# Attention in a fused two-layer kernel: value products behind every fourth score product, and the output turned in the bank of the other turns

## The chip, the cores and the metric

The program runs on one core of a Trainium2 chip. The metric is the device time of one execution in microseconds (us). The engines are TensorE (PE; its weight loads are PEld), VectorE (DVE), ScalarE (ACT), GpSimd (POOL) and SyncE (SP), which issues DMAs.

## The reference

Four sublayers run over 4 x 512 tokens of 256 channels: a selective scan, a mixture of experts, grouped-query attention and a second mixture of experts, each with layer norms and a residual. The change lies in the attention alone, which has 32 heads of 8 channels over 8 key-value heads (the code runs it over 4 batches of 512):

```
q, k = _apply_rope(q, k, s)
qg = q.reshape(b, N_KV, N_GROUPS, s, HEAD_DIM)
scores = jnp.einsum('bkgqd,bkld->bkgql', qg, k) * SCALE
attn = jax.nn.softmax(scores, axis=-1)
out = jnp.einsum('bkgql,bkld->bkgqd', attn, v)
```

## The kernel before

The attention is a chain of 32 steps (`NSTEPS`), one for each batch and key-value head, with four query heads in a step. Steps come in groups of three (`NU`): step `it` has the place `p = it % 3` in its group `grp`. A step's 512 x 512 scores of four heads are 16 blocks of 128 x 512 (`NX`), computed twice. In this text:

- S(c) is `scores` (L1745): queries in rows, for the row maxima. It uses PSUM banks 0 to 2 in turn; VectorE reduces each to a maximum (`maxima`, L1867), and S(c) waits for the maximum of S(c-3).
- T(n) is `transposed` (L1754): keys in rows, with the negated maxima multiplied in. It uses banks 3 to 5 in turn; ScalarE takes exp(n) of each into `probs` (L1844), and T(n) waits for exp(n-3).
- V(k) is `values` (L1765), the product of four blocks of `probs` with the values: four matmuls on 32 columns each, side by side, that the trace shows as eight. V adds up a whole group of three steps in bank 6, 32 rows per head.
- The turns (transposes through TensorE, four matmuls of 128 x 128 each) are Q (`queries`, L1712) of step `it + 2`, M (`with_max`, L1712) of step `it + 1`, K (`keys`, L1720) once a group and O (`output`, L1772) once a group. Q, M and K go into bank 7, from which ScalarE copies. O goes into bank 6.

All engines' orders are written by hand. The loop over n = 0 to 15 in `step` issues T(n), then with n < 8 S(8+n) of the next step, then S of the step after it by the table `EARLY` (S(0) and S(1) at n = 9, up to S(7) at n = 15), then what the `if` lines add: V(3) of the step before at n = 3, Q at n = 5, O at n = 7 of a first step (p = 0), V(0) at n = 10, M at n = 11, V(1) at n = 12, V(2) at n = 14, K at n = 15 of a first step.

A finished group leaves bank 6 thus: VectorE copies the sums to `oT` (`copy_out`, L1881), TensorE turns them (O) back into bank 6, and VectorE divides them by the row sums into `o` (`normalise`, L1886 and L1890). Only then may the next group's first V(0) begin in bank 6: `values` waits for `o_done` there. On VectorE `copy_out` stands among the maxima of the first step, behind that of S(12), and `normalise` behind `with_max` (L1873, L1875) of the same step. Each engine works its instructions off in this order. The first step and the last four are written out, and those between are nine passes of a loop of three.

Of the kernel before, what the change touches and what calls it, by code (L numbers as in the profile page):

```python
# [22 lines left out]
P = 128  # L23
# [15 lines left out]
SLOT = 32  # L39
# [30 lines left out]
def program(nc, a, out, ctx):  # L70
# [18 lines left out]
    ident = sb(ctx, "ident", [P, P])  # L89
# [1338 lines left out]
    NSTEPS = NB * NKV  # L1428
# [3 lines left out]
    with ExitStack() as s:  # L1432
# [183 lines left out]
        with ExitStack() as s0:  # L1616
# [19 lines left out]
            def all_steps(eng, step):  # L1636

                step(0, 0, 0)
                rounds = (NSTEPS - 3) // NU
                with eng.Fori(0, rounds) as r:  # L1640
                    for p in range(1, NU + 1):
                        step(r * NU + p, p % NU, r + p // NU)
                for it in range(rounds * NU + 1, NSTEPS):
                    step(it, it % NU, it // NU)

            def group_size(grp):
# [11 lines left out]
            with nc.Block() as block:  # L1658
# [44 lines left out]
                def _(eng):  # L1703
# [16 lines left out]
                            ins = pe.transpose(PS[0:NU * SLOT, 7, i * P:(i + 1) * P], Ks[:, i, :, :].rearrange("p j r -> p (j r)"), ident[:, :])  # L1720
                        ins.then_inc(k_ps.handle, 1)

                    def queries(it, p, grp_keys):
                        eng.wait_ge(rows_built.handle, rows_built.at(it + 1))
                        eng.wait_ge(k_ready.handle, k_ready.at(grp_keys + 1))
                        if not (isinstance(it, int) and it < 2):
                            eng.wait_ge(qm_ready.handle, qm_ready.at(it - 1 + C_qm))
                        else:
                            eng.wait_ge(q_ready.handle, q_ready.at(it))
                        turn(Qs, p, q_ps)  # L1730
# [26 lines left out]
                    def values(it, p, k, grp):  # L1757
                        eng.wait_ge(p_ready.handle, p_ready.at(NX * it + GQ * (k + 1) + C_p))
                        if k == 0:
                            eng.wait_ge(v_built.handle, v_built.at(it + 1))  # L1760
                            if p == 0:
                                eng.wait_ge(o_done.handle, o_done.at(grp + C_o))
                        last = p == NU - 1 or (isinstance(it, int) and it == NSTEPS - 1)
                        for h in range(GQ):
                            ins = pe.matmul(PS[h * SLOT:(h + 1) * SLOT, 6, :], Vs[:, p, k, :], PT[:, (TB * p + k) % PB_, h, :],  # L1765
                                            start=k == 0 and p == 0, stop=k == TB - 1 and last, tile_position=(0, h * SLOT))
                        ins.then_inc(pv_done.handle, 1)

                    def output(grp):
                        eng.wait_ge(pv_copied.handle, pv_copied.at(grp + 1))  # L1770
                        for i in range(TB):
                            ins = pe.transpose(PS[:, 6, i * P:(i + 1) * P], OT[:, i * P:(i + 1) * P], ident[:, :])  # L1772
                        ins.then_inc(o_ps.handle, 1)

                    def step(it, p, grp):

                        p1, p2, before = (p + 1) % NU, (p + 2) % NU, (p - 1) % NU
                        next1, next2 = exists(it, 1), exists(it, 2)
                        for n in range(NX):
                            transposed(it, p, n)  # L1780
                            if next1 and n < NX // 2:

                                for c in (2 * n, 2 * n + 1) if isinstance(it, int) and it == 0 else (NX // 2 + n,):
                                    scores(it + 1, p1, c, grp + (p + 1) // NU)
                            if next2:
                                for c in EARLY.get(n, ()):
                                    scores(it + 2, p2, c, grp + (p + 2) // NU)
                            if n == 3 and exists(it, -1):
                                values(it - 1, before, TB - 1, grp)
                            if n == 5 and next2:  # L1790
                                queries(it + 2, p2, grp + 1 if p > 0 and group_exists(grp + 1) else grp)
                            if n == 7 and exists(it, -1) and p == 0:
                                output(grp - 1)
                            if n == 10:
                                values(it, p, 0, grp)
                            if n == 11 and next1:
                                with_max(it + 1, p1)
                            if n == 12:
                                values(it, p, 1, grp)
                            if n == 14:  # L1800
                                values(it, p, 2, grp)
                            if n == NX - 1 and p == 0 and group_exists(grp + 1):
                                keys(grp + 1, it + 1 if next1 else None)

                    keys(0, None)
                    queries(0, 0, 0)
# [3 lines left out]
                    with_max(0, 0)  # L1810
                    all_steps(eng, step)
                    values(NSTEPS - 1, (NSTEPS - 1) % NU, TB - 1, 0)
                    output((NSTEPS - 1) // NU)

                @block.scalar
# [45 lines left out]
                def _(eng):  # L1861
# [20 lines left out]

                    def normalise(grp, first, count=NU):
                        eng.wait_ge(o_ps.handle, o_ps.at(grp + 1 + C_ops))
                        out_ = PS[:, 6, :].rearrange("p (n r) -> p n r", r=SLOT)[:, :, 0:count * VW].rearrange("p n (j d) -> p j n d", d=VW)
                        dve.reciprocal(rec[:, 0:count, :], out_[:, :, :, HD]).then_inc(rec_ready.handle, 1)  # L1886
                        eng.wait_ge(rec_ready.handle, rec_ready.at(grp + 1))
                        for j in range(count):
                            to = O[:, :, first + j, :] if isinstance(first, int) else O[:, :, bass.ds(first + j, 1), :].rearrange("p i s n -> p (i s) n")
                            ins = dve.tensor_tensor(to.rearrange("p i (h d) -> p i h d", d=HD), out_[:, j, :, 0:HD].rearrange("p (i h) d -> p i h d", h=GQ),  # L1890
                                                    rec[:, j, :].rearrange("p (i h) -> p i h", h=GQ).unsqueeze(3).to_broadcast([P, TB, GQ, HD]), ALU.mult)
                        ins.then_inc(o_done.handle, 1)

                    def step(it, p, grp):
                        p1, p2 = (p + 1) % NU, (p + 2) % NU
                        for c in range(NX // 2, NX):
                            if exists(it, 1):
                                maxima(it + 1, p1, c)
                            if c == NX // 2 + 4 and exists(it, -1) and p == 0:
                                copy_out(grp - 1, it)  # L1900
                        if exists(it, 1):
                            with_max(it + 1, p1)
                        if exists(it, -1) and p == 0:
                            normalise(grp - 1, it - NU)
                        if exists(it, 2):
                            for c in range(NX // 2):
                                maxima(it + 2, p2, c)

                    for c in range(NX):
                        maxima(0, 0, c)  # L1910
# [170 lines left out]
```

## Time and profile before

| | |
|---|---|
| three runs | 1380.43, 1381.85, 1387.42 us; median 1381.85 us |
| profiled execution | 1385.52 us, span 1383.4 us |
| busy share of the span | PE 75%, PEld 45%, DVE 71%, ACT 52%, POOL 31% |
| granted clock over the span | 0.874 of full |
| largest group | maxima L1867: 512 of 684 ns |
| next groups | exp L1844: 512 of 602 ns; T L1754: 512 of 445 ns; S L1745: 512 of 412 ns; V L1765: 1024 of 607 ns |

Times of the trace are counted from the start of the span. The attention's steps lie at about 642 to 1100 us of it. Matmuls overlap in their pipeline, so the length of a matmul's row is more than it adds; what it adds is read from start to start. A granted clock of 1.00 is 2.4 GHz and 0.5 is 1.2 GHz. The steps written here as p = 0, 1 and 2 at 816.00, 831.20 and 802.56 us are one group's period as an example.

### The profile page before, as it was taken

How to read it: one execution, taken by the hardware profiler on the slowest of the kernel's cores; microseconds unless marked ns; L12 is line 12 of the kernel's file. 1: busy time of each engine (PE TensorE's matmuls, PEld its weight loads, DVE VectorE, ACT ScalarE, POOL GpSimd, SP SyncE). 2: the span in 40 equal slices, each digit the busy share in tenths (PEclk: the TensorE clock that was granted, in tenths of full speed). 3: DMA queues.
4: the chain of work that ended last, by engine and by line, in shares of the span. 5: the costliest groups of instructions: out<-in, count | busy, mean ns of one | idle time of the engine just before them, and what ended most of it. 6: DMA issues, size and time to landing. Idle time of an engine off the chain costs nothing. (4 is left out here: it accounts for less than half of the span.)

```text
span 1383.4 us, 19876 instructions
## 1 busy us (share of the span) xinstructions
PE 1032.3 (75%) x5294; PEld 620.3 (45%) x5294; DVE 976.1 (71%) x1944; ACT 723.5 (52%) x1456; POOL 432.8 (31%) x503
## 2 busy tenths in 40 slices
PE   5488878754789950357999999999999845988830
PEld 2122222222678840254555545455555333777720
DVE  4899999977855538546787877777787257835646
ACT  5766545447334422422766767667667576334422
POOL 0176666652054437050101010101100071034444
PEclk9799999995779985576999999999999966989975
DMA  2030000033023353032000000000000101024424
GB/s 77 24 66 1 0 0 0 0 90 121 1 62 122 122 170 88 1 101 59 22 17 15 23 15 23 15 23 15 16 22 16 53 20 61 1 66 130 129 92 126
DMA packets 60513, 69.39 MB, mean 50 GB/s; under 512 B 9708, under 2 KB 50274, under 8 KB 60450
## 3 DMA queue, kind: packets, MB, share of 16 engines
q1 hardware_dynamic: 51570, 47.57, 11.9%
q0 software_dynamic: 7584, 20.72, 5.1%
q8 instruction: 32, 0.52, 0.2%
q10 hardware_dynamic: 1296, 0.31, 0.1%
q14 instruction: 31, 0.25, 0.1%
HBM read 39.48 MB, written 20.71 MB: 44 GB/s over the span
## 5 line engine op out<-in xcount | busy, mean ns | idle before, releaser
L1867 DVE TENSOR_REDUCE mx<-PS 128x1 f32<-128x512 f32 x512 | 326.5, 684 | 117.0 <-PE PS L1745 114.3
L1844 ACT ACTIVATE probs<-PS 128x512 f32<-128x512 f32 x512 | 277.9, 602 | 133.2 <-PE PS L1754 129.9
L1754 PE MATMUL PS<-qT_max,kT 128*128 128x512 f32 x512 | 224.6, 445 | 2.9 <-ACT qT_max L1834 0.7
L1745 PE MATMUL PS<-kT,qT 128*128 128x512 f32 x512 | 197.4, 412 | 16.8 <-issue 16.5
L804 POOL TENSOR_TENSOR hC<-h,Cb 128x1024 f32<-128x1024 f32 x64 | 150.6, 2353 | 73.6 <-DVE h L781 72.4
L1754 PEld LDWEIGHTS PS<-qT_max,kT 128*128 128x128 f32 x512 | 96.1, 189 | 134.9 <-ACT probs L1844 114.7
L1765 PE MATMUL PS<-probs,v_rows 128*32 128x512 f32 x1024 | 137.1, 607 | 13.8 <-DVE o L1890 13.2
L673 PE MATMUL PS<-hC,ident 128*128 128x512 f32 x256 | 129.2, 628 | 22.4 <-POOL hC L804 21.9
L781 DVE TENSOR_TENSOR_SCAN h<-dA,PS 128x1024 f32<-128x1024 f32 x64 | 145.5, 2275 | 0.0
L1745 PEld LDWEIGHTS PS<-kT,qT 128*128 128x128 f32 x512 | 98.6, 194 | 40.1 <-issue 16.8
L185 PE MATMUL PS<-ident,YN 128*128 128x128 f32 x96 | 26.0, 448 | 115.5 <-ACT YN L255 115.5
L1484 POOL MEMSET q_rows<- 128x32 f32 x30 | 3.9, 128 | 345.6 <-PE PS L1712 345.6
L735 ACT ACTIVATE dA<-dtT,Aneg 128x511 f32<-128x511 f32 (+1 forms) x128 | 83.8, 711 | 32.9 <-DVE h L781 32.8
L770 DVE TENSOR_TENSOR PS<-PS,uT 128x1024 f32<-128x1024 f32 x64 | 78.9, 1232 | 9.8 <-PE PS L657 6.1
L1128 POOL DMA_INDIRECT xg_silu<-xs_silu,gidx_silu x47 | 51.6, 1098 | 100.9 <-PE PS L977 51.5
L673 PEld LDWEIGHTS PS<-hC,ident 128*128 128x128 f32 x256 | 45.8, 195 | 78.8 <-POOL hC L804 43.5
L1128 POOL DMA_INDIRECT xg_gelu<-xs_gelu,gidx_gelu x47 | 44.5, 947 | 105.9 <-PE PS L977 56.8
L185 PEld LDWEIGHTS PS<-ident,YN 128*128 128x128 f32 x96 | 13.9, 203 | 127.1 <-ACT YN L255 127.1
L657 PE MATMUL PS<-bc_stack,sel 96*128 (+1 forms) x128 | 40.9, 403 | 28.6 <-DVEq L761 16.1
L721 ACT ACTIVATE Cb<-PS 128x512 f32<-128x512 f32 x64 | 37.7, 590 | 29.4 <-PE PS L664 29.4
L235 ACT ACTIVATE mv<-mv 128x4 f32<-128x4 f32 x16 | 3.1, 203 | 82.0 <-DVE mv L133 82.0
L1765 PEld LDWEIGHTS PS<-probs,v_rows 128*32 128x32 f32 x1024 | 20.5, 108 | 56.9 <-ACT probs L1844 43.8
(372 smaller groups left out, 2110.9 us busy)
## 6 DMA issues: line engine op xcount, KB each, us to landing
kT<-k_turned SPq DMA_DIRECT2D x128, 64.0 KB, 2.0
ys_silu<-ty_silu SPq DMA_DIRECT2D x47, 128.0 KB, 1.7
ys_gelu<-ty_gelu SPq DMA_DIRECT2D x47, 128.0 KB, 1.7
w_lo_raw<-in_L_ffn_w SPq DMA_DIRECT2D x1, 2816.0 KB
w_lo_raw<-in_L_ffn_w SPq DMA_DIRECT2D x2, 1408.0 KB, 8.0
X<-in_L_attn_x SPq DMA_DIRECT2D x4, 512.0 KB, 6.6
x_silu<-X SPq DMA_DIRECT2D x1, 2048.0 KB, 7.5
xs_silu<-YN SPq DMA_DIRECT2D x1, 2048.0 KB, 7.5
```

The source lines that it names most:

```text
L657: ins = pe.matmul(PB[:, n, :], sel[:, GN * (u % NPAIR) + n, :], stack[:, tok], start=True, stop=True)
L673: ins = pe.matmul(PY, ident[:, :], hC[:, u % 4, n, :], start=(g == 0 and n == 0), stop=(g == NPAIR - 1 and n == GN - 1))
L735: ins = act.activation(dA[:, u % 4, n, 1:L], dtT[:, k, tok1], ACT.Exp, scale=Aneg[:, k, g * GN + n:g * GN + n + 1])
L770: dve.tensor_tensor(PD[:, u % 2, :, :], PB, uT[:, u // NPAIR, tok].unsqueeze(1).to_broadcast([P, GN, L]), ALU.mult)\
L781: dve.tensor_tensor_scan(h[:, u % 2, :, :].rearrange("p n l -> p (n l)"), dA[:, u % 4, :, :].rearrange("p n l -> p (n l)"), PD[:, u % 2, : ...
L804: pool.tensor_tensor(hC[:, u % 4, :, :], h[:, u % 2, :, :], Cb[:, g, :, :], ALU.mult)\
L1128: pool.indirect_dma_start(out=XG[:, g % 4, :], out_offset=None, in_=xs[:, :], in_offset=bass.IndirectOffsetOnAxis(ap=gidx[:, g:g + 1], axi ...
L1745: pe.matmul(PS[:, (NX * p + c) % MB, :], QT[:, p, i * P:(i + 1) * P], KT[:, p, h, :], start=True, stop=True).then_inc(s_ps.handle, 1)
L1754: pe.matmul(PS[:, SB0 + (NX * p + n) % SB, :], KT[:, p, h, k * P:(k + 1) * P], QM[:, p, :], start=True, stop=True)\
L1765: ins = pe.matmul(PS[h * SLOT:(h + 1) * SLOT, 6, :], Vs[:, p, k, :], PT[:, (TB * p + k) % PB_, h, :], start=k == 0 and p == 0, stop=k == T ...
L1844: act.activation(PT[:, (TB * p + k) % PB_, h, :], PS[:, SB0 + (NX * p + n) % SB, :], ACT.Exp, scale=float(HD) ** -0.5).then_inc(p_ready.ha ...
L1867: dve.tensor_reduce(mx[:, p, c:c + 1], PS[:, (NX * p + c) % MB, :], AX.X, ALU.max).then_inc(max_done.handle, 1)
```

## The change

V stands at n = 3, 7, 11 and 15: V(0) goes from n = 10 to 7, V(1) from 12 to 11, V(2) from 14 to 15. M, at n = 11, now follows V(1) instead of S(3), and K at n = 15 follows V(2). O goes into bank 7, from n = 7 of a group's first step to n = 15 of its second step, behind V(2), and waits there for the ScalarE copy of the M turn before it. V(0) of a first step waits for `copy_out` (`pv_copied`) instead of `normalise` (`o_done`); Q in a third step waits for `o_done` instead, since it writes bank 7 next. On VectorE `copy_out` goes one maximum earlier, and `normalise` from the first step's middle to the second step's end, and reads bank 7. Two steps at the beginning are now written out and three at the end.

```diff
--- before.py
+++ after.py
@@ -1636,11 +1636,12 @@
             def all_steps(eng, step):
 
                 step(0, 0, 0)
-                rounds = (NSTEPS - 3) // NU
+                step(1, 1, 0)
+                rounds = (NSTEPS - 4) // NU
                 with eng.Fori(0, rounds) as r:
-                    for p in range(1, NU + 1):
+                    for p in range(2, NU + 2):
                         step(r * NU + p, p % NU, r + p // NU)
-                for it in range(rounds * NU + 1, NSTEPS):
+                for it in range(rounds * NU + 2, NSTEPS):
                     step(it, it % NU, it // NU)
 
             def group_size(grp):
@@ -1720,8 +1721,10 @@
                             ins = pe.transpose(PS[0:NU * SLOT, 7, i * P:(i + 1) * P], Ks[:, i, :, :].rearrange("p j r -> p (j r)"), ident[:, :])
                         ins.then_inc(k_ps.handle, 1)
 
-                    def queries(it, p, grp_keys):
+                    def queries(it, p, grp_keys, grp_out=None):
                         eng.wait_ge(rows_built.handle, rows_built.at(it + 1))
+                        if grp_out is not None:
+                            eng.wait_ge(o_done.handle, o_done.at(grp_out + C_o))
                         eng.wait_ge(k_ready.handle, k_ready.at(grp_keys + 1))
                         if not (isinstance(it, int) and it < 2):
                             eng.wait_ge(qm_ready.handle, qm_ready.at(it - 1 + C_qm))
@@ -1758,18 +1761,20 @@
                         eng.wait_ge(p_ready.handle, p_ready.at(NX * it + GQ * (k + 1) + C_p))
                         if k == 0:
                             eng.wait_ge(v_built.handle, v_built.at(it + 1))
-                            if p == 0:
-                                eng.wait_ge(o_done.handle, o_done.at(grp + C_o))
+                            if p == 0 and not (isinstance(grp, int) and grp == 0):
+                                eng.wait_ge(pv_copied.handle, pv_copied.at(grp))
                         last = p == NU - 1 or (isinstance(it, int) and it == NSTEPS - 1)
                         for h in range(GQ):
                             ins = pe.matmul(PS[h * SLOT:(h + 1) * SLOT, 6, :], Vs[:, p, k, :], PT[:, (TB * p + k) % PB_, h, :],
                                             start=k == 0 and p == 0, stop=k == TB - 1 and last, tile_position=(0, h * SLOT))
                         ins.then_inc(pv_done.handle, 1)
 
-                    def output(grp):
+                    def output(grp, last_max=None):
                         eng.wait_ge(pv_copied.handle, pv_copied.at(grp + 1))
+                        if last_max is not None:
+                            eng.wait_ge(qm_ready.handle, qm_ready.at(last_max + 1 + C_qm))
                         for i in range(TB):
-                            ins = pe.transpose(PS[:, 6, i * P:(i + 1) * P], OT[:, i * P:(i + 1) * P], ident[:, :])
+                            ins = pe.transpose(PS[:, 7, i * P:(i + 1) * P], OT[:, i * P:(i + 1) * P], ident[:, :])
                         ins.then_inc(o_ps.handle, 1)
 
                     def step(it, p, grp):
@@ -1788,19 +1793,19 @@
                             if n == 3 and exists(it, -1):
                                 values(it - 1, before, TB - 1, grp)
                             if n == 5 and next2:
-                                queries(it + 2, p2, grp + 1 if p > 0 and group_exists(grp + 1) else grp)
-                            if n == 7 and exists(it, -1) and p == 0:
-                                output(grp - 1)
-                            if n == 10:
+                                queries(it + 2, p2, grp + 1 if p > 0 and group_exists(grp + 1) else grp, grp if p == NU - 1 else None)
+                            if n == 7:
                                 values(it, p, 0, grp)
+                            if n == 11:
+                                values(it, p, 1, grp)
                             if n == 11 and next1:
                                 with_max(it + 1, p1)
-                            if n == 12:
-                                values(it, p, 1, grp)
-                            if n == 14:
+                            if n == NX - 1:
                                 values(it, p, 2, grp)
                             if n == NX - 1 and p == 0 and group_exists(grp + 1):
                                 keys(grp + 1, it + 1 if next1 else None)
+                            if n == NX - 1 and p == 1 and not (isinstance(grp, int) and grp == 0):
+                                output(grp - 1, it + 1 if next1 else None)
 
                     keys(0, None)
                     queries(0, 0, 0)
@@ -1810,6 +1815,7 @@
                     with_max(0, 0)
                     all_steps(eng, step)
                     values(NSTEPS - 1, (NSTEPS - 1) % NU, TB - 1, 0)
+                    eng.wait_ge(o_done.handle, o_done.at((NSTEPS - 1) // NU + C_o))
                     output((NSTEPS - 1) // NU)
 
                 @block.scalar
@@ -1882,7 +1888,7 @@
 
                     def normalise(grp, first, count=NU):
                         eng.wait_ge(o_ps.handle, o_ps.at(grp + 1 + C_ops))
-                        out_ = PS[:, 6, :].rearrange("p (n r) -> p n r", r=SLOT)[:, :, 0:count * VW].rearrange("p n (j d) -> p j n d", d=VW)
+                        out_ = PS[:, 7, :].rearrange("p (n r) -> p n r", r=SLOT)[:, :, 0:count * VW].rearrange("p n (j d) -> p j n d", d=VW)
                         dve.reciprocal(rec[:, 0:count, :], out_[:, :, :, HD]).then_inc(rec_ready.handle, 1)
                         eng.wait_ge(rec_ready.handle, rec_ready.at(grp + 1))
                         for j in range(count):
@@ -1896,15 +1902,15 @@
                         for c in range(NX // 2, NX):
                             if exists(it, 1):
                                 maxima(it + 1, p1, c)
-                            if c == NX // 2 + 4 and exists(it, -1) and p == 0:
+                            if c == NX // 2 + 3 and exists(it, -1) and p == 0:
                                 copy_out(grp - 1, it)
                         if exists(it, 1):
                             with_max(it + 1, p1)
-                        if exists(it, -1) and p == 0:
-                            normalise(grp - 1, it - NU)
                         if exists(it, 2):
                             for c in range(NX // 2):
                                 maxima(it + 2, p2, c)
+                        if p == 1 and not (isinstance(grp, int) and grp == 0):
+                            normalise(grp - 1, it - NU - 1)
 
                     for c in range(NX):
                         maxima(0, 0, c)
```

The first place is TensorE in a loop pass, in the first step of a group from S(15) (n = 7) on. Before, O stands behind S(15), and V(0) behind T(10) and S(2); L1772 is O and L1765 is V.

```order
L1745 MATMUL PS<-kT,qT 128x512
L1770 REGISTER_ALU
L1772 MATMUL PS<-ident,oT 128x128 x4
L1754 MATMUL PS<-qT_max,kT 128x512 x2
L1744 ISA
L1745 MATMUL PS<-kT,qT 128x512
L1744 REGISTER_ALU
L1745 MATMUL PS<-kT,qT 128x512
L1754 MATMUL PS<-qT_max,kT 128x512
L1744 REGISTER_ALU
L1745 MATMUL PS<-kT,qT 128x512
L1765 MATMUL PS<-probs,v_rows 32x512 x4
```

The same place after the change, where L1748, L1757 and L1768 are S, T and V:

```order
L1748 MATMUL PS<-kT,qT 128x512
L1768 MATMUL PS<-probs,v_rows 32x512 x4
L1757 MATMUL PS<-qT_max,kT 128x512 x2
L1747 ISA
L1748 MATMUL PS<-kT,qT 128x512
L1747 REGISTER_ALU
L1748 MATMUL PS<-kT,qT 128x512
L1757 MATMUL PS<-qT_max,kT 128x512
```

O is gone from here, and V(0) stands where it stood, ahead of T(8) and T(9). The second place is TensorE at the end of a group's second step. Before, from T(14) to the first T of the third step:

```order
L1754 MATMUL PS<-qT_max,kT 128x512
L1765 MATMUL PS<-probs,v_rows 32x512 x4
L1753 REGISTER_ALU
L1754 MATMUL PS<-qT_max,kT 128x512
L1744 REGISTER_ALU
L1745 MATMUL PS<-kT,qT 128x512
L1752 REGISTER_ALU
L1753 REGISTER_ALU
L1754 MATMUL PS<-qT_max,kT 128x512
```

After, from the second of S(5) and S(6) to the first T of the group's third step, the loop's branch between them; L1777 is O.

```order
L1748 MATMUL PS<-kT,qT 128x512
L1757 MATMUL PS<-qT_max,kT 128x512 x2
L1747 REGISTER_ALU
L1748 MATMUL PS<-kT,qT 128x512
L1768 MATMUL PS<-probs,v_rows 32x512 x4
L1775 REGISTER_ALU
L1777 MATMUL PS<-ident,oT 128x128 x4
L1641 REGISTER_ALU
L1641 COMPARE_AND_BRANCH
L1757 MATMUL PS<-qT_max,kT 128x512
```

V(2) has gone behind T(15) and S(7), and O stands between it and the next step. The third place is VectorE: before, `with_max`, `normalise` and the next maximum in the middle of a first step (L1886 and L1890 are `normalise`).

```order
L1872 ISA
L1873 TENSOR_SCALAR q_rows<-mx 128x16
L1875 SCALAR_TENSOR_TENSOR q_rows<-mx,q_rows 128x16
L1884 REGISTER_ALU
L1886 RECIPROCAL rec<-PS 128x48
L1890 ISA
L1890 TENSOR_TENSOR o<-PS,rec 128x4x32
L1890 ISA
L1890 TENSOR_TENSOR o<-PS,rec 128x4x32
L1890 ISA
L1890 TENSOR_TENSOR o<-PS,rec 128x4x32
L1866 REGISTER_ALU
L1867 TENSOR_REDUCE mx<-PS 128x1
```

After, at the end of a second step and of the loop's pass, the last maximum of S(7), `normalise`, and the maxima of the third step, which follow the branch (the rows behind it are those of the steps written out).

```order
L1873 TENSOR_REDUCE mx<-PS 128x1
L1890 REGISTER_ALU
L1892 RECIPROCAL rec<-PS 128x48
L1896 ISA
L1896 TENSOR_TENSOR o<-PS,rec 128x4x32
L1896 ISA
L1896 TENSOR_TENSOR o<-PS,rec 128x4x32
L1896 ISA
L1896 TENSOR_TENSOR o<-PS,rec 128x4x32
L1641 REGISTER_ALU
L1641 COMPARE_AND_BRANCH
L1873 TENSOR_REDUCE mx<-PS 128x1 x8
```

`normalise` now stands between the maximum of S(7) and that of S(8).

## Rows read from the trace of the kernel before

**Rows 1.** Windows: us, each engine's busy time (instructions), granted clock, DMA share, GB/s.

```profile
654.70:1076.90 422.20, 408.59 (x2234) 218.90 (x2234) 330.36 (x587) 294.79 (x550) 43.53 (x169) 1.00 0.08 18
802.56:816.00 13.44, 13.34 (x74) 7.05 (x73) 10.50 (x18) 9.63 (x19) 1.27 (x5) 1.00 0.08 20
816.00:831.20 15.20, 13.96 (x81) 7.85 (x80) 12.21 (x24) 10.07 (x19) 1.26 (x5) 1.00 0.07 17
831.20:844.87 13.67, 13.58 (x76) 7.09 (x73) 10.43 (x18) 9.84 (x20) 2.14 (x8) 1.00 0.08 19
...
1079.30:1082.00 2.70, 2.70 (x14) 1.58 (x14) 0.00 (x0) 1.61 (x3) 0.00 (x0) 0.51 0.00 0
```

**Rows 2.** Waits of 660 to 1080: us in total, times, longest us.

```profile
PEld PS L1754 <- ACT probs L1844: 104.9, 139, 0.8
...
PE PS L1765 <- DVE o L1890: 13.2, 10, 2.1
```

**Rows 3.** Timeline, TensorE, first step of a group: start, length, idle before.

```profile
817.62 0.42 PE L1745 MATMUL PS<-kT,qT 128*128 128x512 f32 x1
817.97 1.06 PE L1765 MATMUL PS<-probs,v_rows 128*32 128x512 f32 x8
818.96 0.50 PE L1754 MATMUL PS<-qT_max,kT 128*128 128x512 f32 x1
819.30 0.40 PE L1745 MATMUL PS<-kT,qT 128*128 128x512 f32 x1
...
821.38 0.60 PE L1772 MATMUL PS<-ident,oT 128*128 128x128 f32 x4
821.73 0.70 PE L1754 MATMUL PS<-qT_max,kT 128*128 128x512 f32 x2
...
822.95 0.42 PE L1745 MATMUL PS<-kT,qT 128*128 128x512 f32 x1
824.61 1.07 PE L1765 MATMUL PS<-probs,v_rows 128*32 128x512 f32 x8 [1.24 <-DVE o L1890]
```

**Rows 4.** Timeline, VectorE, the same step.

```profile
819.74 0.69 DVE L1867 TENSOR_REDUCE mx<-PS 128x1 f32<-128x512 f32 x1 [0.47 <-PE PS L1745]
...
823.18 0.45 DVE L1886 RECIPROCAL rec<-PS 128x48 f32<-128x48 f32 x1
...
824.38 2.69 DVE L1867 TENSOR_REDUCE mx<-PS 128x1 f32<-128x512 f32 x4
```

**Rows 5.** Timeline, TensorE, n = 7 to 9, first and last of nineteen.

```profile
680.66 0.39 PE L1745 MATMUL PS<-kT,qT 128*128 128x512 f32 x1
680.88 1.00 PE L1754 MATMUL PS<-qT_max,kT 128*128 128x512 f32 x2
681.72 0.63 PE L1745 MATMUL PS<-kT,qT 128*128 128x512 f32 x2
...
1061.81 0.91 PE L1754 MATMUL PS<-qT_max,kT 128*128 128x512 f32 x2
1062.56 0.63 PE L1745 MATMUL PS<-kT,qT 128*128 128x512 f32 x2
```

**Rows 6.** Timeline, ScalarE, beside the first of them.

```profile
680.24 0.60 ACT L1829 ACTIVATE qT<-PS 128x512 fp32r<-128x512 f32 x1
680.73 2.55 ACT L1844 ACTIVATE probs<-PS 128x512 f32<-128x512 f32 x5
```

**Rows 7.** Timeline, TensorE, the last two steps.

```profile
1074.52 0.40 PE L1745 MATMUL PS<-kT,qT 128*128 128x512 f32 x1
...
1078.31 1.06 PE L1765 MATMUL PS<-probs,v_rows 128*32 128x512 f32 x8 [2.06 <-DVE o L1890]
...
1093.50 0.73 PE L1754 MATMUL PS<-qT_max,kT 128*128 128x512 f32 x2
...
1096.34 1.06 PE L1765 MATMUL PS<-probs,v_rows 128*32 128x512 f32 x8 [0.69 <-ACT probs L1844]
```

**Rows 8.** Timeline, ScalarE, the last step.

```profile
1094.03 1.09 ACT L1844 ACTIVATE probs<-PS 128x512 f32<-128x512 f32 x2 [0.57 <-PE PS L1754]
```

## Prediction

> **What bounds the kernel now.** I read the page's slices for the stage, then windows over its steps, then the waits, then TensorE's timeline through one group, and last the timelines of VectorE and ScalarE at the places where TensorE has a gap. Over thirty steps TensorE is busy 408.6 of 422.2 us, VectorE 330.4 and ScalarE 294.8, at a granted clock of 1.00 [rows 1]. So the stage ends when TensorE has worked off its list, and what a change gives is gaps that leave that list. A group takes 15.20 us for its first step, 13.67 and 13.44 for the others, 42.31 in all [rows 1].
>
> The waits name one gap outright: V for VectorE's `o`, 13.2 us in ten waits, the longest 2.1 [rows 2]. It is V(0) of each first step: bank 6 is free only when `normalise` is through. The same list has 104.9 us of T's weight loads waiting for `probs`; these loads run ahead of the matmuls, so most of that costs nothing, and the timeline must say which part does. T and S follow each other 0.22 to 0.24 us apart [rows 5], 0.23 below. T(8) and T(9) stand with no S between them, and S(0) follows T(8) after 0.84 us in the first case shown and 0.75 in the last, instead of 0.46: T(9) waits 0.38 and 0.29 us for exp(6) [rows 5]. The reason is on ScalarE: the copy of the Q turn, begun at 680.24, stands ahead of exp(6), which begins at 680.73 and needs 0.60 [rows 6]. This happens in the second and third steps, 19 of them from step 2 to 29. In a first step the O turn stood ahead of T(8), and the pair of T takes 0.70 instead of 1.00 [rows 3, 5].
>
> **The change part by part.** The sum is made against the profiled 1385.52 us (span 1383.4), which is 3.7 above the median 1381.85; I carry the difference over to the median.
>
> *V(0) no longer waits for `normalise`.* S(2) began at 822.95 and V(0) at 824.61, 1.66 us later [rows 3]; S(11) to V(3), without a wait, is 0.35. The gap is thus 1.31 (the idle alone 1.24). Nine first steps lie before the last: 9 x 1.31 = 11.8 us; by the idle alone 11.2. The wait put in its place is for the copy to `oT`. It is the one that O had, and O began in the very slot that V(0) now takes, at 821.38, with no idle before it [rows 3]; the copy stands a maximum earlier now. So I take no new wait.
>
> *T(9).* V(0) now stands between S(15) and T(8). It lasts 0.99 to the next T, and around a V, S(11) to S(12), pass 1.68 us where two paces would be 0.46: a V adds 1.22 [rows 3]. The exp(6) that was 0.3 to 0.4 late is through by then. 19 x 0.35 = 6.6 us; none if the wait moves to a later T.
>
> *`normalise` at the end of the second step.* Work and counts are unchanged, but on VectorE it now holds the maxima of S(8) and after of the third step, and it can't begin before O, which is queued on TensorE behind V(2). From S(7) at 0: V(2) at 0.35, O at 1.34, T(0) at 1.69 (a turn takes 0.35 to the next T, 821.38 to 821.73 [rows 3]), S(8) at about 2.0 (0.3 for the first step behind a turn, as the 0.34 behind a V), then six paces to S(11) at 3.4. O's row is 0.60 long [rows 3]; a VectorE instruction begins 0.04 to 0.05 after the matmul that it waits for (819.30 + 0.40, 819.74 [rows 3, 4]). So the reciprocal begins at 2.0, the next maximum 1.20 later (823.18 to 824.38) at 3.2, and this ends 0.69 after, at 3.9 [rows 4]. S(11) needs its bank: it goes at 3.93, a new wait of 0.53. The V(3) behind it lets VectorE catch up. Nine third steps: 4.8 us lost. Bounds: nothing, if S(11) comes later than I count; 10.8, if the loop's branch behind `normalise` adds as much as `normalise` itself (1.2 per wait). I take 4.8, since all its parts have rows.
>
> *The last two steps.* Before, V(0) of step 30 waited 2.06 us, and behind that wait the granted clock is 0.51, the lower level, from 1079.3 to 1082 [rows 1, 7]. There are no S in these steps, and a quarter (T four times, then V) goes: T 0.99 behind V, its exp 0.53 later (1093.50 to 1094.03 [rows 7, 8]), 0.60 for the exp, 0.05, the fourth T, 0.33 to V: 2.5 us. From S(15) at 1074.52, V(0) comes at 1074.85, then a quarter of 2.5, one with M of 2.9, four of 2.5, and V(3) 1.35 behind the last V(2), with O between: 1091.6, against 1096.34 [rows 7], 4.7 earlier. The final copy waits for the tenth `normalise`, which ends some 0.4 later than V(3) does. Gain 4.3; the bound below is the wait alone, 2.1.
>
> *Turns beside V.* M goes behind V(1) 31 times, K and O behind V(2) 10 times each, 51 turns. The row has the T behind V holding the next S up by 0.11 (0.34 against 0.23 [rows 3]). A turn directly behind V could pay such a hold of its own, or save one by sharing it: between 5.6 us lost and 5.6 won (51 x 0.11). No row has this neighbourhood, so I take the middle, nothing.
> The Trainium skill, TensorEngine Tiling (Array Packing), section Key Properties, says that a change of tiling mode drains TensorE. V uses column tiles, and there are eight changes a step before and after; by that rule this term is nothing, as I took it. The same page's Gotcha 2 sets column tiling against transposes of fp32; were a turn behind a V a change of its own by it, the time would be the 5.6 us longer of the second rival. No trace of before can show which.
>
> *Start and loop.* Two steps instead of one are written out ahead, nine passes remain, and the stage before is untouched: nothing. In step 0 V(0) falls into a stretch that waits for maxima, which could give up to one V, 1.2 us.
>
> Sum: 11.8 + 6.6 - 4.8 + 4.3 = 17.9 us. The profiled execution would take 1367.6 us, and the median 1363.9, 1.3% less; the group's 42.31 would become about 40.8.
>
> **The rivals.** A difference within 0.5% (6.9 us) can't be told from no change; the three runs alone lie 7 us apart.
>
> 1. T(9)'s wait moves on rather than goes: ScalarE has a copy of Q and one of M among sixteen exps, and V(0), V(1) standing earlier may leave T(10) or T(15), which stands without an S ahead, waiting instead. Against it: ScalarE is busy 9.6 to 10.1 us of a step [rows 1]. Then 6.6 less is gained: 1370.5.
> 2. A turn behind V pays a hold of its own, 0.11 x 51: 1369.5.
> 3. The other way: turns share V's hold, and S(11) doesn't wait. 17.9 + 5.6 + 4.8 = 28.3 gained: 1353.5.
> 4. The change doesn't do what it says: V(0) finds another wait at its new place, of the old size, for `oT`'s copy. Then 11.8 and the 2.1 of step 30 are missing, 4.0 gained: 1378, which measures as the same. O's start without idle at that place speaks against it.
> 5. Slower: VectorE held by `normalise` at the end of the second step, in front of the maxima that TensorE's banks need. All else gains 22.7 us, so from a wait of 2.5 us in each of nine third steps it decides; at 3.5 the time would be 1391. The 0.53 of above would have to be five times as long, `normalise` over three us instead of 1.2 [rows 4].
>
> **How the numbers follow.** Chances: forecast 0.60, first rival 0.12, second 0.08, third 0.12, fourth 0.05, fifth 0.03. The likeliest is 1364 us. The range goes from 1355 (most of the third rival's gain) to 1372 (the first with a longer S(11) wait) and leaves out the fourth, the fifth and the outer part of the third. Faster by over 0.5%: the forecast and the first three rivals, 0.92; the fourth rival is the most of the same, with a little of the first, 0.05; slower 0.03.
>
> **What the profile would show.** Right: V in TensorE's timeline with no idle named `o`; T(8) to S(0) in about 0.57 behind V(0) in every step; in third steps a gap of about half a microsecond ahead of S(11), with `normalise` just before the maximum of S(8); steps of about 13.5 us (15.20 less 1.31 and less O's 0.4), 13.7 (13.67 less 0.35 and with O) and 13.6 (13.44 less 0.35 and with 0.53); the last V(3) some 16.8 us behind S(15) of step 30 instead of 21.8, with the clock at 1.00 around V(0). Wrong, if V(0) idles on `oT`, if T(9) or a later T still has its gap, if the gap at S(11) is longer than 1 us, or if T behind M, K or O comes later than 0.35 us after the turn.

## The result, and the profile after

The changed kernel takes 1373.43 us (median of six runs, 1371.17 to 1373.79), the kernel before 1382.46 beside it (six runs). The ratio is 0.9923, with a 95% interval of 0.9902 to 0.9944: faster by 0.8%, some 9 to 11 us, where 18 were forecast. The median lies 1.4 us above the forecast's 1372; the kernel before was 0.6 us slower beside it than in the forecast's runs, and as a ratio the top of the range, 1372 of 1381.85, is 0.9929. The profiled execution took 1373.72 us (span 1371.9), 11.8 less than that of before. From the first S of step 0 to the first matmul of the output projection, the attention went from 469.57 to 457.51 us, so all of the gain, 12.06 us, lies there.

Windows over nine groups, the third, first and second step of one group, and the last steps (columns as in [rows 1]):

```profile
676.56:1063.33 386.77, 380.59 (x2093) 202.92 (x2089) 306.92 (x550) 266.08 (x513) 40.32 (x156) 1.00 0.08 19
800.55:814.77 14.22, 13.52 (x75) 7.00 (x73) 11.51 (x22) 9.35 (x18) 1.28 (x5) 1.00 0.06 14
814.77:828.36 13.59, 13.59 (x80) 7.42 (x77) 11.04 (x20) 9.35 (x18) 1.26 (x5) 1.00 0.08 19
828.36:842.06 13.70, 13.70 (x79) 7.34 (x77) 10.40 (x18) 9.82 (x19) 2.13 (x8) 1.00 0.10 24
1069.40:1087.00 17.60, 16.00 (x92) 5.94 (x88) 1.17 (x5) 12.89 (x25) 0.00 (x0) 1.00 0.00 0
```

A group takes 14.22 + 13.59 + 13.70 = 41.51 us, where it took 42.31 [rows 1] and about 40.8 were forecast. The first step lost its gap, 15.20 to 13.59. The second is as long as before with O now in it. The third, 13.44 before, has grown by 0.78. The last window shows the granted clock at 1.00 behind V(0) of step 30, where it had fallen to 0.51 [rows 1].

The waits (us in total, times, longest):

```profile
PEld PS L1757 <- ACT probs L1850: 68.2, 110, 0.9
...
PE PS L1748 <- DVE mx L1873: 6.2, 9, 1.0
```

The row of V for `o`, 13.2 us in [rows 2], is gone, and the weight loads of T wait for `probs` a third less, 68.2 us where it was 104.9. New is S waiting for a maximum, on TensorE itself, nine times.

TensorE around V(0) of a first step: S(15), V(0), T(8) with T(9), and S(0).

```profile
819.99 0.40 PE L1748 MATMUL PS<-kT,qT 128*128 128x512 f32 x1
820.31 1.07 PE L1768 MATMUL PS<-probs,v_rows 128*32 128x512 f32 x8
821.31 0.74 PE L1757 MATMUL PS<-qT_max,kT 128*128 128x512 f32 x2
821.88 0.62 PE L1748 MATMUL PS<-kT,qT 128*128 128x512 f32 x2
```

V(0) follows S(15) by 0.32 us, without an idle, in the slot in which O had stood. T(8) to S(0) takes 0.57, which is a V's usual hold and two paces: T(9) no longer waits (1.00 us of T against 0.74 here, [rows 5]). Both gains are as forecast.

TensorE at the beginning of a third step: O, S(8), T(3), S(11) and V(3).

```profile
800.14 0.66 PE L1777 MATMUL PS<-ident,oT 128*128 128x128 f32 x4
...
800.86 0.39 PE L1748 MATMUL PS<-kT,qT 128*128 128x512 f32 x1
...
802.02 0.39 PE L1757 MATMUL PS<-qT_max,kT 128*128 128x512 f32 x1
803.11 0.50 PE L1748 MATMUL PS<-kT,qT 128*128 128x512 f32 x1 [0.70 <-DVE mx L1873]
803.54 1.06 PE L1768 MATMUL PS<-probs,v_rows 128*32 128x512 f32 x8
```

T(3) to S(11) is 1.09 us instead of 0.23, and V(3) follows S(11) by 0.43 instead of 0.35 [rows 3]. VectorE beside it: the last maximum of the second step, `normalise`, and the first of the third.

```profile
799.60 0.68 DVE L1873 TENSOR_REDUCE mx<-PS 128x1 f32<-128x512 f32 x1
800.83 0.46 DVE L1892 RECIPROCAL rec<-PS 128x48 f32<-128x48 f32 x1 [0.55 <-PE PS L1777]
801.43 0.71 DVE L1896 TENSOR_TENSOR o<-PS,rec 128x128 f32 x3
802.36 2.48 DVE L1873 TENSOR_REDUCE mx<-PS 128x1 f32<-128x512 f32 x4 [0.22 <-PE PS L1748]
```

The reciprocal begins at 800.83, 0.69 after O's start (0.65 in the forecast's working). The three products end at 802.14; the next maximum begins at 802.36. The row names S(8) for the 0.22 us in between, but S(8) began at 800.86, long before. Among the instructions that VectorE's sequencer handles, which the rows leave out, the trace has the loop's compare-and-branch there, at 801.95, and the first one behind it at 802.22.

A smaller wait that had no term in the sum stands later in the same step: M, T(14) with T(15), and S(7),

```profile
811.19 0.66 PE L1713 MATMUL PS<-ident,q_rows 128*128 128x128 f32 x4
...
812.83 0.78 PE L1757 MATMUL PS<-qT_max,kT 128*128 128x512 f32 x2
813.45 0.40 PE L1748 MATMUL PS<-kT,qT 128*128 128x512 f32 x1
```

and ScalarE's copy of M with the exps from exp(12) on.

```profile
811.98 0.60 ACT L1840 ACTIVATE qT_max<-PS 128x512 fp32r<-128x512 f32 x1 [1.28 <-PE PS L1713]
812.47 2.06 ACT L1850 ACTIVATE probs<-PS 128x512 f32<-128x512 f32 x4
```

T(14) to S(7) takes 0.62 us instead of 0.46: M stands behind V(1) now, the copy of M begins at 811.98, exp(12) only at 812.47, and T(15) waits for it. In the other two steps of this group the same distance is 0.52, and the copy of M begins 0.69 after M instead of 0.79.

The last two steps: S(15) of step 30, V(0), and the last V(3).

```profile
1068.10 0.40 PE L1748 MATMUL PS<-kT,qT 128*128 128x512 f32 x1
1068.42 1.07 PE L1768 MATMUL PS<-probs,v_rows 128*32 128x512 f32 x8
...
1086.30 1.06 PE L1768 MATMUL PS<-probs,v_rows 128*32 128x512 f32 x8
```

From S(15) to the last V(3) it is 18.2 us, where it was 21.8 [rows 7] and the forecast's working gives 17.1 (its list of signs says 16.8, a slip).

### The profile page after: what moved, and what is told of

The parts are those of the page before. It is cut to its first block and busy times, and to the rows that moved or that the text cites. A ratio compares the mean times of both kernels' runs of the same rounds, so it can differ in the third digit from the quotient of the medians.

```text
span 1371.9 us, 19868 instructions
## 1 busy us (share of the span) xinstructions
PE 1029.9 (75%) x5294; PEld 617.7 (45%) x5294; DVE 973.9 (71%) x1944; ACT 713.1 (52%) x1456; POOL 425.6 (31%) x503
## 5 line engine op out<-in xcount | busy, mean ns | idle before, releaser
L1873 DVE TENSOR_REDUCE mx<-PS 128x1 f32<-128x512 f32 x512 | 320.1, 683 | 104.5 <-PE PS L1748 102.6
L1850 ACT ACTIVATE probs<-PS 128x512 f32<-128x512 f32 x512 | 267.5, 603 | 88.4 <-PE PS L1757 88.4
L1748 PE MATMUL PS<-kT,qT 128*128 128x512 f32 x512 | 200.2, 418 | 22.5 <-issue 16.2
L1757 PE MATMUL PS<-qT_max,kT 128*128 128x512 f32 x512 | 209.7, 431 | 2.3 <-ACT probs L1850 1.6
L1768 PE MATMUL PS<-probs,v_rows 128*32 128x512 f32 x1024 | 136.4, 605 | 0.0
L1757 PEld LDWEIGHTS PS<-qT_max,kT 128*128 128x128 f32 x512 | 94.0, 189 | 91.1 <-ACT probs L1850 68.2
L1748 PEld LDWEIGHTS PS<-kT,qT 128*128 128x128 f32 x512 | 99.2, 194 | 55.2 <-DVE mx L1873 25.5
L1128 POOL DMA_INDIRECT xg_silu<-xs_silu,gidx_silu x47 | 44.6, 950 | 110.3 <-PE PS L977 60.2
L1840 ACT ACTIVATE qT_max<-PS 128x512 fp32r<-128x512 f32 x32 | 19.2, 599 | 63.4 <-PE PS L1713 63.4
```

What stands on the lines that cost most here:

```text
L1128: pool.indirect_dma_start(out=XG[:, g % 4, :], out_offset=None, in_=xs[:, :], in_offset=bass.IndirectOffsetOnAxis(ap=gidx[:, g:g + 1], axi ...
L1748: pe.matmul(PS[:, (NX * p + c) % MB, :], QT[:, p, i * P:(i + 1) * P], KT[:, p, h, :], start=True, stop=True).then_inc(s_ps.handle, 1)
L1757: pe.matmul(PS[:, SB0 + (NX * p + n) % SB, :], KT[:, p, h, k * P:(k + 1) * P], QM[:, p, :], start=True, stop=True)\
L1850: act.activation(PT[:, (TB * p + k) % PB_, h, :], PS[:, SB0 + (NX * p + n) % SB, :], ACT.Exp, scale=float(HD) ** -0.5).then_inc(p_ready.ha ...
L1873: dve.tensor_reduce(mx[:, p, c:c + 1], PS[:, (NX * p + c) % MB, :], AX.X, ALU.max).then_inc(max_done.handle, 1)
```

## The experiments

All are edits of the changed kernel. The group's period is read from one K turn to the next in the trace, the wait at S(11) as the distance from T(3) less 0.23, in a pass of the loop.

| kernel | ratio to before | 95% interval | group, us | wait at S(11), us |
|---|---|---|---|---|
| before | 1 | | 42.33 | none |
| the change | 0.9923 | 0.9902 to 0.9944 | 41.51 | 0.86 |
| normalise behind the maximum of S(10) | 0.9853 | 0.9832 to 0.9873 | 40.54 | none |
| loop's pass begins a step later | 0.9891 | 0.9873 to 0.9909 | 41.19 | 0.53 |
| K and O ahead of V(2) | 0.9872 | 0.9855 to 0.9890 | 40.80 | 0.17 |
| M ahead of V(1) | 0.9925 | 0.9907 to 0.9943 | 41.42 | 0.87 |
| V at the old places | 0.9972 | 0.9961 to 0.9982 | 42.43 | 1.00 |
| normalise behind S(10)'s maximum, V at the old places | 0.9902 | 0.9885 to 0.9919 | 41.36 | none |
| normalise behind S(10)'s maximum, all turns ahead of V | 0.9859 | 0.9842 to 0.9875 | 40.43 | none |

**Normalise moved within the change.** It goes behind the maximum of S(10) in the third step; step 2 is written out, since the loop can't leave a first time out. So two things differ from the change: the place of `normalise`, and the place of the loop's branch, which now lies behind the third step. The next experiment takes them apart.

```diff
+                step(2, 2, 0)
-                rounds = (NSTEPS - 4) // NU
+                rounds = (NSTEPS - 5) // NU
...
+                            if c == NX // 2 + 2 and p == 2 and not (isinstance(grp, int) and grp == 0):
+                                normalise(grp - 1, it - NU - 2)
...
-                        if p == 1 and not (isinstance(grp, int) and grp == 0):
+                        if p == 1 and isinstance(it, int) and it == NSTEPS - 1:
                             normalise(grp - 1, it - NU - 1)
```

> The changed kernel with normalise behind the maximum of S(10) of the third step instead of the end of the second; step 2 is written out for it, so the loop's branch lies behind the third step. Theory A (VectorE, held at the end of the second step by the wait for O and then by normalise and the loop's branch, makes S(11) of the third step late by 0.86 us): the gap ahead of S(11) goes, the third step takes 13.3 us instead of 14.2, and nine of them give some 8 us, ratio to the kernel before about 0.986. Rival B (VectorE has no room for normalise in any place; the 1.2 us only delay the next maxima or the Q turn that waits for o_done): a gap ahead of Q or S(14) takes its place, ratio 0.991 to 0.993 as now.

Ratio 0.9853: theory A holds. Its third step, TensorE first (T(3), S(11), V(3)), then VectorE (`normalise` and the five maxima behind it):

```profile
837.07 0.39 PE L1758 MATMUL PS<-qT_max,kT 128*128 128x512 f32 x1
837.30 0.39 PE L1749 MATMUL PS<-kT,qT 128*128 128x512 f32 x1
837.62 1.06 PE L1769 MATMUL PS<-probs,v_rows 128*32 128x512 f32 x8
```

```profile
838.14 0.45 DVE L1893 RECIPROCAL rec<-PS 128x48 f32<-128x48 f32 x1
838.73 0.69 DVE L1897 TENSOR_TENSOR o<-PS,rec 128x128 f32 x3
839.34 3.07 DVE L1874 TENSOR_REDUCE mx<-PS 128x1 f32<-128x512 f32 x5
```

S(11) follows T(3) by 0.23 us. `normalise` begins at 838.14 without an idle, while V(3), from 837.62, keeps TensorE, and the maxima follow right behind it. Window over this third step:

```profile
835.60:848.77 13.17, 13.17 (x76) 7.02 (x74) 11.14 (x22) 9.35 (x18) 1.27 (x5) 1.00 0.06 15
```

The third step is 13.17 us, shorter by 1.05 than with the change alone. No wait ahead of Q or S(14), as the rival had it, took its place. Only the first step is 0.08 us longer (13.67), by the wait of T(15), which goes with the loop's first step. The 1.2 us of VectorE are free here, where with the branch behind them they held TensorE for 0.86.

**The loop's pass shifted by a step.** Only the three lines of the loop differ, as in the first experiment; all instructions of a step stay where they are.

```diff
+                step(2, 2, 0)
-                rounds = (NSTEPS - 4) // NU
+                rounds = (NSTEPS - 5) // NU
                 with eng.Fori(0, rounds) as r:
-                    for p in range(2, NU + 2):
+                    for p in range(3, NU + 3):
```

> The changed kernel with step 2 written out too, so that the loop's branch lies behind the third step, not between normalise and the maximum of S(8). Where the third step is written out in the changed kernel, S(11) waits 0.33 us less than in the loop. If that is the branch on VectorE, the third steps go from 14.2 to about 13.9 us, 3 us in all: ratio 0.990. If the branch costs nothing there, 0.992 as now.

Ratio 0.9891, a little more than expected; the group is 0.32 us shorter, so of the first experiment's 0.97 the place of `normalise` alone is worth 0.65. T(3) and S(11) of a third step, and VectorE beside it (the products of `normalise` and the maxima of the third step):

```profile
838.87 0.40 PE L1758 MATMUL PS<-qT_max,kT 128*128 128x512 f32 x1
839.63 0.50 PE L1749 MATMUL PS<-kT,qT 128*128 128x512 f32 x1 [0.36 <-DVE mx L1874]
```

```profile
838.29 0.69 DVE L1897 TENSOR_TENSOR o<-PS,rec 128x128 f32 x3
838.89 2.47 DVE L1874 TENSOR_REDUCE mx<-PS 128x1 f32<-128x512 f32 x4
```

The distance is 0.76 us, the wait thus 0.53, which is what the forecast had worked out without a branch. The maximum of S(8) begins 0.60 after the first of the products; in the change it was 0.93, with the branch between. The change itself shows the same: its one third step that is written out, step 29, has a wait of 0.53 too.

**K and O ahead of V(2).**

```diff
-                            if n == NX - 1:
-                                values(it, p, 2, grp)
                             if n == NX - 1 and p == 0 and group_exists(grp + 1):
                                 keys(grp + 1, it + 1 if next1 else None)
                             if n == NX - 1 and p == 1 and not (isinstance(grp, int) and grp == 0):
                                 output(grp - 1, it + 1 if next1 else None)
+                            if n == NX - 1:
+                                values(it, p, 2, grp)
```

> The changed kernel with K and O ahead of V(2) at n = 15 instead of behind it; normalise stays at the end of the second step and the loop's branch behind it. Theory: normalise is late because O is queued behind V(2), so with O about 1.0 us earlier it begins when the maximum of S(7) is done, ends about 0.6 us earlier, and the wait ahead of S(11), 0.86 us in the loop, shrinks to 0.2 to 0.4: the group's period goes from 41.5 to about 41.0 us, 5 us in all, ratio 0.988 to 0.990. Rival: the length of normalise and the branch alone hold S(11), and when it begins is no matter: period 41.5, ratio 0.992.

Ratio 0.9872, a group of 40.80, both a little better than the theory said, and clear of the rival. O, V(2), T(3) and S(11), then VectorE, the reciprocal and the first maxima of the third step:

```profile
838.31 0.60 PE L1777 MATMUL PS<-ident,oT 128*128 128x128 f32 x4
838.84 1.06 PE L1768 MATMUL PS<-probs,v_rows 128*32 128x512 f32 x8
...
841.33 0.39 PE L1757 MATMUL PS<-qT_max,kT 128*128 128x512 f32 x1
841.73 0.50 PE L1748 MATMUL PS<-kT,qT 128*128 128x512 f32 x1
```

```profile
839.47 0.45 DVE L1892 RECIPROCAL rec<-PS 128x48 f32<-128x48 f32 x1
...
840.98 2.48 DVE L1873 TENSOR_REDUCE mx<-PS 128x1 f32<-128x512 f32 x4 [0.22 <-issue]
```

O runs ahead of V(2), `normalise` starts at 839.47 right behind the maximum of S(7), and S(11) follows T(3) by 0.40. The loop's branch is still behind `normalise`: 0.22 us before the maximum, now without a releaser in its row, since VectorE waited for no engine.

**V back at the old places, O and normalise as in the change.**

```diff
-                            if n == 7:
+                            if n == 10:
                                 values(it, p, 0, grp)
-                            if n == 11:
-                                values(it, p, 1, grp)
                             if n == 11 and next1:
                                 with_max(it + 1, p1)
-                            if n == NX - 1:
+                            if n == 12:
+                                values(it, p, 1, grp)
+                            if n == 14:
                                 values(it, p, 2, grp)
```

> The changed kernel with V(0), V(1), V(2) and M back at n = 10, 12, 14 and 11 in the old order; O in bank 7 at the end of the second step stays. By the sum of the prediction with the sizes measured so far: V(0)'s wait of 1.31 us stays away in ten first steps, the wait of T(9) comes back in nineteen steps (6.6 us lost), the wait ahead of S(11) stays; ratio 0.995 to 0.997. Rival: the spacing of V is worth nothing, because what T(9) no longer waits comes back ahead of T(15) and S(3) and behind the M turn; then the ratio is 0.992 as with all of the change.

Ratio 0.9972, at the top of what was expected: the spacing is worth 0.5%, 6.8 us by the two ratios (their intervals allow 3 to 10), and 8.6 us of the attention in the two profiles. In a first step S(15), T(8) with T(9) and S(0), and in a third step T(3) and S(11):

```profile
817.26 0.40 PE L1748 MATMUL PS<-kT,qT 128*128 128x512 f32 x1
817.50 0.98 PE L1757 MATMUL PS<-qT_max,kT 128*128 128x512 f32 x2
818.32 0.62 PE L1748 MATMUL PS<-kT,qT 128*128 128x512 f32 x2
...
841.41 0.40 PE L1757 MATMUL PS<-qT_max,kT 128*128 128x512 f32 x1
842.64 0.50 PE L1748 MATMUL PS<-kT,qT 128*128 128x512 f32 x1 [0.83 <-DVE mx L1873]
```

T(9)'s wait is back (0.82 us from T(8) to S(0)), and now in first steps too, where O no longer covers it. S(11) waits 1.00. The group is 42.43 us, as long as before: 42.33, less V(0)'s 1.31, and 0.36 for T(9) in the first step, 1.00 at S(11) and 0.08 behind it, make 42.46. Moving O alone thus gave V(0)'s wait back within the group. What this kernel still gains over the one before lies at the end: S(15) of step 30 to the last V(3) takes 17.8 us here, against 21.8 before and 18.2 with the change. The gain there is thus that of O's move, and the new places cost 0.4 of it.

**The same with normalise in the better place.** The edits are those of the first experiment and of the one just shown.

> Normalise behind the maximum of S(10) of the third step, as in the run that took the gap ahead of S(11) away, and V(0), V(1), V(2) and M at their old places and in the old order (n = 10, 12, 14 and 11). If the gain of the spacing is the wait of T(9) alone, 0.36 us a step and now in first steps too, where O no longer stands ahead of T(8), less the small holds that the new places brought (0.15 to 0.2 us a group), the group's period goes from 40.5 to about 41.4 us; ratio 0.991 to 0.992. If the two parts of the change only help together, more: 42 us or over, ratio 0.996.

Ratio 0.9902, a group of 41.36, near what was expected without the rival: T(8) to S(0) is 0.82 to 0.83 in all three steps, and S(11) doesn't wait. The two parts add up, within 0.1 us a group; neither needs the other.

**M ahead of V(1).** The two `if` of n = 11 change places.

```diff
-                            if n == 11:
-                                values(it, p, 1, grp)
                             if n == 11 and next1:
                                 with_max(it + 1, p1)
+                            if n == 11:
+                                values(it, p, 1, grp)
```

> The changed kernel with the M turn ahead of V(1) instead of behind it. If a turn directly behind V costs a hold of its own (0.41 us to the next T instead of 0.35) and makes T(15) wait for an exp behind ScalarE's late copy of M (T(14) to S(7) takes 0.52 to 0.62 instead of 0.46), a step gets 0.1 to 0.2 us shorter, 3 to 6 us in all: ratio 0.988 to 0.990. If these are only paid somewhere else, 0.992 as now.

Ratio 0.9925, the same as with the change, so the expected gain is a miss. TensorE from S(3) on: M, V(1), S(4), T(14) with T(15), S(7):

```profile
809.14 0.50 PE L1748 MATMUL PS<-kT,qT 128*128 128x512 f32 x1
809.48 0.60 PE L1713 MATMUL PS<-ident,q_rows 128*128 128x128 f32 x4
810.01 1.07 PE L1768 MATMUL PS<-probs,v_rows 128*32 128x512 f32 x8
...
811.34 0.39 PE L1748 MATMUL PS<-kT,qT 128*128 128x512 f32 x1
...
812.26 0.62 PE L1757 MATMUL PS<-qT_max,kT 128*128 128x512 f32 x2
812.73 0.40 PE L1748 MATMUL PS<-kT,qT 128*128 128x512 f32 x1
```

T(15)'s wait is gone (0.47 us from T(14) to S(7)). But V(1) follows M by 0.53 where the next T behind a turn needs 0.35, and S(3) to S(4) now takes 2.20 us against 2.15 in the change (809.76 to 811.91). Three times 0.05 lost against 0.28 won leaves 0.13; the group is 0.09 shorter, some 0.9 us in all, which the ratio can't tell.

**Normalise in the better place, and all turns ahead of V.** The edits of the first and the third experiment, and M ahead of V(1), together.

> Normalise behind the maximum of S(10) of the third step, and every turn that stands beside a V ahead of it: M ahead of V(1), K and O ahead of V(2). What is left above the bare list of TensorE is 0.3 us a group, of which T(15)'s wait for an exp behind the late copy of M is 0.05 to 0.16 in one to three steps and the hold behind a turn behind a V 0.06 each. With the turns ahead, T(15)'s wait goes: period 40.3 to 40.5, ratio 0.983 to 0.985. If a V behind a turn pays the same hold, 40.5 and 0.985, as without it.

Ratio 0.9859, a group of 40.43 against the first experiment's 40.54. T(15)'s wait is gone (T(14) to S(7) takes 0.46) and the period is within the expectation, but the ratio is no lower than without the turns moved: the ratios 0.9853 and 0.9859 are one within their intervals. Both beat the change by 0.6 to 0.7%, and the first experiment's kernel, at 1361.58 us, is the simplest of the fastest.

## Why the direction was right and the gain too large

- *V(0)'s wait, 11.8 us:* right. The row is gone, V(0) takes O's slot without an idle, and at its old place with O moved it follows S(2) by 0.32 us in first steps, where it had been 1.66.
- *T(9), 6.6 us:* right. T(8) to S(0) went from 0.82 to 0.57, and 0.11 of the 0.57 is the hold that V(0) had brought at its old place too: 0.36 a step, 6.8 us in 19 steps. The gap comes back with the old places. That experiment's 6.8 by the ratios isn't this term, though: its gap stands in all three steps of a group, and the 0.92 us a group are 3 x 0.36 and 0.14 more ahead of S(11), less the 0.28 of T(15) below.
- *`normalise` at the end of the second step, 4.8 us lost:* the place and the mechanism were right, the size was not. The working gave 0.53 a step. Measured are 0.86 and 0.08 more between S(11) and V(3). The shifted loop, which takes the branch away and nothing else, has 0.53. So the branch on VectorE was the missing 0.33; the working had named it as a bound, but took 4.8 "since all its parts have rows". This is the step that failed most: it let rows that exist stand for all that there is. The first pass waits 0.26 longer still (1.12, over the 1 us that the prediction had named as a sign of being wrong), with the products and the next maximum 1.20 apart on VectorE instead of 0.93; why, no run shows. Over eight third steps in the loop and one written out that is 8 x 0.33 + 0.26 + 9 x 0.08 = 3.6 us.
- *T(14) and T(15):* no term, and it should have been one. The first rival had named T(15), at the price of the whole of T(9)'s gain; the measured wait is 0.16 + 0.06 + 0.06 = 0.28 a group, over nine to ten groups some 2.7 us. With M ahead of V(1) the wait is gone, so its cause is ScalarE's copy of M coming later. Of the 0.16, 0.10 goes with the first step of the loop's pass: in the shifted loop T(14) to S(7) is 0.62 in first steps and 0.52 in third ones. There the copy begins 0.1 us later behind M in every one of these kernels, before the change too (0.72 against 0.64); what ScalarE does in that time is not shown.
- *The last two steps, 4.3 us:* 3.5 measured (18.2 against 21.8 us to V(3), and 3.89 instead of 3.78 us from V(3) to the projection's first matmul). Each quarter took 2.6 instead of 2.5, the one with M 3.26 instead of 2.9 (V(1) to V(2)), and the last V(2) to V(3) 1.58 instead of 1.35.
- *Turns beside V, nothing:* about right. S(3) to S(4) with V(1) and M between takes 2.15 us behind and 2.20 ahead; two paces, a V of 1.22 and a turn of 0.44 (0.35 and the hold of 0.09 behind it) make 2.12. A turn behind a V is held for some 0.06 itself (T follows M and O by 0.41, not 0.35, which the prediction had named as a sign of being wrong) and saves about half of that behind it (the next S follows that T by 0.31, not 0.34). The Trainium skill's rule of the drain (TensorEngine Tiling (Array Packing), section Key Properties) gave the same nothing; the runs don't separate the drain from other causes of the hold.
- *Start, nothing:* T(0) of step 0 to T(0) of step 1 went from 18.25 to 17.91 us.

One gain was left out of the count, which began with step 2: T(9) of step 1. T(8) to S(0) took 1.13 us there before and takes 0.58 now; with the 0.11 of hold that is 0.66.

The sum after the runs: 17.9 - 3.6 - 2.7 - 0.8 + 0.3, with 0.2 more for T(9) and 0.7 for step 1, is 12.0 us, against 12.06 measured in the attention. So the direction came from two gains that were sized right, and the gain was too large by two waits, at S(11) and at T(15), and by the end.

## What to carry to other kernels

Work that leaves the critical engine's path must be looked up again on the engine that it goes to: 1.2 us of VectorE were free behind the maximum of S(10) and, with the loop's branch, cost 0.86 us per group at the pass's end, because VectorE there waited in its queue for O, which TensorE issues last. A loop's branch is part of that queue; here it cost nothing where VectorE had slack, 0.17 with O ahead of V(2), and all of its 0.33 where the next maximum was waited for. And a cost that no row of before shows isn't nothing: the branch made no idle of its own because it ran beside a maximum.

## What the runs showed of the hardware

The loop's branch appears as 0.22 us of idle on VectorE ahead of the first maximum of a pass, and is put down to a matmul that ended long before in one kernel and to no releaser in another. Before the change it ran from 831.13 us on, beside the last maximum of the pass (831.05 to 831.74), and VectorE then waited for S(8) anyway, so that it could not be seen.

The drop of the clock at the end of the attention did not vanish with V(0)'s wait: in the change the granted clock is 1.00 from 1069.40 to 1087.00, and falls in the first tiles of the projection. Their window:

```profile
1090.20:1095.30 5.10, 4.38 (x23) 4.15 (x24) 1.18 (x3) 2.38 (x7) 1.25 (x1) 0.67 0.78 252
```

The 0.67 is a mean of the two levels: 1.00 (2.4 GHz) from 1087.0 to 1091.7, and 0.50 (1.2 GHz) from 1091.8 to 1095.1. Just before, from 1087.0 to 1090.2, TensorE was busy 1.00 of 3.20 us, waiting for the last copy to `oT` and the last `normalise`. Before the change the same tiles (1100.1 to 1105.3) had 1.00; the clock had been at 0.51 some 20 us earlier, behind V(0)'s wait [rows 1, 7], and was at 0.50 again from 1110.1 to 1116.8.
